# First half's image tokens as rows in two tiles of 98, and the first four batches by groups of two

## The diff under test

Image tokens of batches 0 to 3 are handled as rows after the coordinates: two tiles (n = 0, 1) of 98 tokens on the partitions, features along the columns. Coordinates, squared spinors and a row of ones stay feature-major in `coord_spin` and are the stationary side of a product that gives manifold rows with K0 in column 128. Means and variances of rows come from `bn_stats` and `bn_aggr` on DVE. Gamma and the centering are folded into `w_tokens`, beta and the output bias into `b_tokens`. Products with the identity turn tiles from rows to columns and back. q and k of all batches are made by groups of two batches (354 columns), text and image together. Image tokens of batches 4 to 7 stay feature-major, use two banks, and all but their embedding, coordinates and manifold product now follow `scores(0)`. Loads of the patches and of `w_patch` are split in two, the parameters in three; `position` is made on the chip; `h_beta`, `decay_pair` and part of `decay_keys` move between DVE, POOL and ACT. `WARM_UPS` goes from 10 to 6.

New helpers on PE (`ident` is the 128 x 128 identity, TILE = 98, SPLIT = 3):

```diff
+            def bias_row():
+                pe.wait_ge(ident_ready, 2)
+                mm(bank(AV, D, slice(ONE_ROW, CODE_ROWS)), P("b_embed"), ident[:], start=True, stop=True)...
+            def fuse_token_weights():
+                pe.wait_ge(w_gamma_ready, 1)
+                mm(bank(POST_Y, D), center, w_gamma[:], start=True, stop=True).then_inc(w_tokens_done, 1)
+            def fuse_token_bias():
...
+                mm(bank(AV, D, slice(0, TILE)), beta_rows[:], P("tok_out"), start=True, stop=False)
+                mm(bank(AV, D, slice(0, TILE)), out_bias_rows[:], ident[:], start=False, stop=True)...
+            def turn_x(n):
+                mm(rows_place(n, 0), tile(x_tok, n), ident[:], start=True, stop=True).then_inc(x_turned, 1)
+            def manifold_rows(n):
...
+                mm(rows_place(n, 1, D + 1), tile(coord_spin, n), w_manifold[:], start=True, stop=True)...
+            def turn_enhanced(n):
+                mm(cols_place(n, 0), enh_rows[:, n, :], ident[0:TILE, 0:TILE], start=True, stop=True)...
+            def project_rows(n):
+                mm(rows_place(n, 1), enh_cols[:, n, :], w_tokens[:], start=True, stop=True)...
+            def turn_h(n):
+                mm(cols_place(n, 1), h_rows[:, n, :], ident[0:TILE, 0:TILE], start=True, stop=True)...
+            def turn_rows(n):
+                mm(cols_place(n, 0), x_rows[:, n, :], ident[0:TILE, 0:TILE], start=True, stop=True)...
+            def project_qk(g):
...
+                mm(bank(QK_BANKS[g][0]), qkv[:, 0:D], gcols(xn, g), start=True, stop=True).then_inc(q_done, 1)
...
+                mm(bank(QK_BANKS[g][1]), qkv[:, D:2 * D], gcols(xn, g), start=True, stop=True).then_inc(k_done, 1)
```

On DVE (the ACT steps between them copy `enh_cols` and raise the variances to the power -1/2 by Ln and Exp):

```diff
+            def enhance_rows(n):
+                dve.scalar_tensor_tensor(out=enh_rows[:, n, :], in0=rows_place(n, 1),
+                                         scalar=bank(ROW_BANKS[n][1], 1, slice(0, TILE), at=D), in1=x_rows[:, n, :],
+                                         op0=ALU.mult, op1=ALU.add).then_inc(enh_rows_ready, 1)
+            def enh_stats(n):
+                dve.bn_stats(row_sums[:, 0, n, :], enh_rows[:, n, :]).then_inc(enh_summed, 1)
+                dve.wait_ge(enh_summed, n + 1)
+                dve.bn_aggr(row_stats[:, 0, n, :], row_sums[:, 0, n, :]).then_inc(enh_stats_ready, 1)
+            def token_rows(n):
+                dve.scalar_tensor_tensor(out=h_rows[:, n, :], in0=rows_place(n, 1), scalar=row_rstd[:, 0, 1, n:n + 1],
+                                         in1=b_tokens[:], op0=ALU.mult, op1=ALU.add).then_inc(h_rows_ready, 1)
+            def normalize_rows(n):
+                dve.tensor_scalar(x_rows[:, n, :], h_rows[:, n, :], row_stats[:, 1, n, 0:1], row_rstd[:, 1, 1, n:n + 1],
+                                  ALU.subtract, ALU.mult).then_inc(rows_normed, 1)
+            def keep_image(n):
+                dve.tensor_copy(images_of(xn, PER * n, PER), by_image(cols_place(n, 0))).then_inc(xn_image_ready, 1)
```

The order of PE's work:

```diff
             keep_warm(WARM_UPS, POST_Y)
-            pe.wait_ge(patch_w_loaded, 16)
-            embed(0, 0, PATCH_CHUNKS)
-            coordinates(0)
-            manifolds(0)
-            center_set(TEXT_A)
-            tok_center(0)
-            variance_set(TEXT_A)
-            tok_variance(0)
-            embed(1, 0, PATCH_CHUNKS)
-            tok_project(0)
-            project_q(TEXT_A)
-            center_set(IMG_A)
-            coordinates(1)
-            project_k(TEXT_A)
-            variance_set(IMG_A)
-            manifolds(1)
-            project_q(IMG_A)
-            project_k(IMG_A)
-            values(0)
-            tok_center(1)
-            center_set(TEXT_B)
-            tok_variance(1)
-            variance_set(TEXT_B)
-            tok_project(1)
-            scores(0)
-            center_set(IMG_B)
-            project_q(TEXT_B)
-            project_k(TEXT_B)
-            variance_set(IMG_B)
-            values(1)
+            embed(0, 0, SPLIT)
+            bias_row()
+            embed(0, SPLIT, PATCH_CHUNKS)
+            center_text(0)
+            coordinates(0)
+            turn_x(0)
+            turn_x(1)
+            fuse_token_weights()
+            manifold_rows(0)
+            manifold_rows(1)
+            variance_text(0)
+            turn_enhanced(0)
+            turn_enhanced(1)
+            fuse_token_bias()
+            project_rows(0)
+            project_rows(1)
+            center_text(1)
+            turn_h(0)
+            embed(1, 0, 2)
+            turn_rows(0)
+            turn_h(1)
+            turn_rows(1)
+            variance_text(1)
+            project_qk(0)
+            embed(1, 2, PATCH_CHUNKS)
+            coordinates(1)
+            project_qk(1)
+            manifolds()
+            scores(0)
+            tok_center()
+            values(0)
+            tok_variance()
+            values(1)
             scores(1)
             denominators(0)
             attend(0)
-            project_q(IMG_B)
-            project_k(IMG_B)
+            tok_project()
+            img_center()
             values(2)
+            img_variance()
             scores(2)
+            center_text(2)
+            center_text(3)
             denominators(1)
             attend(1)
+            variance_text(2)
+            variance_text(3)
             values(3)
             scores(3)
+            project_qk(2)
+            attend(2)
+            project_qk(3)
+            values(4)
             project_out(0)
-            attend(2)
-            values(4)
             variance_out(0)
             scores(4)
```

The order of DVE's work in the attention loop, up to the masks of batch 4:

```diff
+            enhance()
+            mask(0)
             projection_bias()
             add_value_bias(0)
             running_sums(0)
             running_sums(1)
-            mask(0)
-            normalize_set(IMG_B)
+            elu_q(1)
+            pair_queries(1)
+            elu_k(1)
             add_value_bias(1)
+            mask(1)
+            tok_normalize()
+            tokens_out()
+            divide(0)
+            add_value_bias(2)
             running_sums(2)
             running_sums(3)
-            mask(1)
-            elu_q(TEXT_B)
-            divide(0)
-            add_value_bias(2)
-            pair_queries(TEXT_B)
-            elu_k(TEXT_B)
+            projection_weights()
+            img_normalize()
             mask(2)
-            elu_q(IMG_B)
+            normalize_text(2)
             divide(1)
             add_value_bias(3)
-            pair_queries(IMG_B)
-            elu_k(IMG_B)
+            normalize_text(3)
             mask(3)
-            decay_keys(IMG_B)
+            elu_q(2)
+            pair_queries(2)
+            elu_k(2)
+            elu_q(3)
+            elu_k(3)
+            pair_queries(3)
             running_sums(4)
             running_sums(5)
             divide(2)
             add_value_bias(4)
             residual(0)
             mask(4)
```

The loads (SP queue, then ACT queue):

```diff
-            sp.dma_start(patch_w[:], w_patch).then_inc(patch_w_loaded, 16)
+            sp.dma_start(patch_w[:, 0:SPLIT, :], w_patch[:, 0:SPLIT, :]).then_inc(patch_w_loaded[0], 16)
             sp.dma_start(prm[:, 0:EARLY_COLS], params[:, 0:EARLY_COLS]).then_inc(early_params_loaded, 16)
-            sp.dma_start(patch_in[:, 1, :, :], patches[:, 1, :, :]).then_inc(patches_loaded[1], 16)
-            sp.dma_start(prm[:, EARLY_COLS:PARAM_COLS], ...
+            sp.dma_start(patch_w[:, SPLIT:PATCH_CHUNKS, :], ...
+            sp.dma_start(prm[:, EARLY_COLS:MID_COLS], ...
+            sp.dma_start(patch_in[:, 1, SPLIT:PATCH_CHUNKS, :], ...
+            sp.dma_start(prm[:, MID_COLS:LOADED_COLS], ...
...
-            nc.scalar.dma_start(patch_in[:, 0, :, :], patches[:, 0, :, :]).then_inc(patches_loaded[0], 16)
+            for c in range(2):
+                part = slice(c * SPLIT, (c + 1) * SPLIT)
+                nc.scalar.dma_start(patch_in[:, 0, part, :], ...
             nc.scalar.dma_start(text of batches 0 to 3) ...
+            nc.scalar.dma_start(patch_in[:, 1, 0:SPLIT, :], ...
             nc.scalar.dma_start(text of batches 4 to 7) ...
```

More of the change, by code:

```diff
@@ L88, in build @@
         x_tok = sb("x_tok", [128, 2, TOK_HALF])
-        coord_spin = sb("coord_spin", [128, 2, TOK_HALF])
-        manifold, x_enh, tok_sq, tok_log, tok_rstd, tok_n = [patch_in[:, :, n, :] for n in range(PATCH_CHUNKS)]
-        h = sb("h", [128, COLS])
+        coord_spin = sb("coord_spin", [CODE_ROWS, 2, TOK_HALF])
+        manifold, x_enh, tok_sq, tok_log, tok_rstd, tok_n = [patch_in[:, 1, n, :] for n in range(PATCH_CHUNKS)]
+        h_img, img_sq, img_rstd = [patch_in[:, 0, n, :] for n in range(3)]
+        ident = sb("ident", [128, 128])
+        mean_tab = sb("mean_tab", [128, 128])
+        w_manifold = sb("w_manifold", [CODE_ROWS, D + 1])
+        spinor_ones = sb("spinor_ones", [CODES, D])
+        beta_rows = sb("beta_rows", [128, TILE])
+        out_bias_rows = sb("out_bias_rows", [128, TILE])
+        w_gamma = sb("w_gamma", [128, D])
+        w_tokens = sb("w_tokens", [128, D])
```

(179 more changed lines are left out.)

542 lines of the change are left out of this document (304 added, 238 removed).

## What the kernel has to compute

```python
x = patches @ W_patch + b_patch + pos_embed               # 8 x 49 tokens, 768 -> 128
coords = x @ W_coord + b_coord                            # 8 wide
spinor = x @ W_spinor + b_spinor                          # 4 wide
K0 = sum(spinor * spinor, axis=-1)
x_enh = (coords @ W_embed + b_embed) * K0[..., None] + x
tokens = layernorm(x_enh) * ln_gamma + ln_beta            # over the 128 features
h = concatenate([tokens @ W_out + b_out, txt], axis=1)    # 8 x 177 x 128
q, k, v = split(layernorm(h) @ W_qkv + b_qkv)             # 8 heads of 16
q, k = (elu(q) + 1) / 4 * lam**idx, (elu(k) + 1) * lam**-idx
att = cumulative linear attention of q, k, v, divided by q . cumsum(k)
h = h + layernorm(att @ W_out + b_out) * ln_g + ln_b
h = h + moe_ffn(layernorm(h))      # softmax-pooled tokens choose 2 of 8 experts for each batch
```

## Baseline

| | before |
|---|---|
| median of 3 runs | 123.34 us (123.27 to 123.41) |
| profiled execution, its own time | 122.99 us |
| its span in the trace | 121.1 us |
| mean granted TensorE clock | 0.997 |
| PE busy | 106.1 us (88%) |
| PEld busy | 82.5 us (68%) |
| DVE busy | 67.6 us (56%) |
| ACT busy | 76.4 us (63%) |
| POOL busy | 44.2 us (37%) |

### One profiled run, no edit

One profiled execution on the slowest core, in us unless ns is written; L12 is line 12 of the kernel. 1 busy time (PEld: TensorE's weight loads), 2 busy tenths in 40 slices (PEclk: granted clock), 3 DMA queues, 4 the chain that ended last, 5 costly groups with the idle time before them and its releaser, 6 DMA issues.

```text
span 121.1 us, 2472 instructions
## 1 busy us (share of the span) xinstructions
PE 106.1 (88%) x842; PEld 82.5 (68%) x842; DVE 67.6 (56%) x209; ACT 76.4 (63%) x185; POOL 44.2 (37%) x58
## 2 busy tenths in 40 slices
PE   5976899686999989996998978988899999999990
PEld 5964666534666665664565546667799999999980
DVE  5022566977498998587555985759464151112121
ACT  2102579855997537647674569954996777667730
POOL 2003006004935957070403079284640995100000
PEclk9999999999999999999999999999999999999998
DMA  3995989500000000000000000000000010010000
GB/s 70 390 411 168 315 381 479 218 0 5 0 5 5 0 0 0 5 0 0 5 0 0 0 0 3 8 0 0 0 30 0 30 35 0 30 33 0 30 30 30
DMA packets 3083, 8.22 MB, mean 68 GB/s; under 512 B 256, under 2 KB 2304, under 8 KB 2944
## 3 DMA queue, kind: packets, MB, share of 16 engines
q1 hardware_dynamic: 1872, 6.96, 15.0%
q10 hardware_dynamic: 1200, 1.13, 2.9%
HBM read 7.36 MB, written 0.72 MB: 67 GB/s over the span
## 4 chain that ended last, share of the span: by engine, by line
PE 56%; ACT 18%; DVE 11%; DMA 5%; issue 4%; POOL 4%; DVEq 0%
PE ps L1083 56%; DMA patch_in<-patches 5%; DVE q_pair L801 2%; ACT hid_slots L632 2%; DVE score_bias L902 2%; ACT qk_sum L621 1%; POOL s_all L418 1%; DVE score_neg_max L898 1%; POOL s_all L420 1%; ACT L686 1%; ACT L678 1%; DVE k_seq L808 1%; POOL k_dec L395 1%; ACT q_seq L504 1%; ACT sq L611 1%
## 5 line engine op out<-in xcount | busy, mean ns | idle before, releaser
L455 POOL COPY w_slots<-expert_w 128x1029 f32 x8 | 8.5, 1094 | 10.0 <-issue 5.6
L1083 PE MATMUL ps<-hid_slots,w_slots 128*128 128x177 f32 x64 | 11.1, 315 | 0.9 <-ACT hid_slots L632 0.9
L418 POOL TENSOR_SCALAR_AFFINE_SELECT s_all<-s_all 128x256 f32<-128x256 f32 x16 | 7.0, 459 | 12.3 <-ACT s_all L580 12.3
L1083 PEld LDWEIGHTS ps<-hid_slots,w_slots 128*128 128x128 f32 x64 | 9.9, 190 | 2.0 <-issue 1.1
L1083 PE MATMUL ps<-sq,prm 128*128 128x354 f32 (+2 forms) x24 | 9.9, 495 | 1.3 <-ACT sq L607 0.7
L632 ACT ACTIVATE hid_slots<-ps,w_slots 128x177 f32<-128x177 f32 x32 | 10.4, 418 | 1.0 <-PE ps L1083 1.0
L1083 PE MATMUL ps<-k_sum,w_slots 128*128 128x177 f32 x64 | 10.8, 315 | 0.0
L1047 DVE SCALAR_TENSOR_TENSOR rden<-eo_slots,gate_all,acc_sb 128x177 f32<-128x177 f32 x8 | 3.9, 485 | 11.4 <-ACT eo_slots L693 11.4
L1083 PE MATMUL ps<-q_pair,k_dec 32*128 32x98 f32 (+1 forms) x128 | 8.6, 380 | 1.8 <-ACT sq L599 1.2
L1083 PEld LDWEIGHTS ps<-k_sum,w_slots 128*128 128x128 f32 x64 | 9.9, 190 | 0.3
L580 ACT ACTIVATE s_all<-ps 128x904 f32<-128x904 f32 x8 | 7.4, 922 | 4.1 <-PE ps L1083 4.1
(11 more groups left out here) (142 smaller groups left out, 245.6 us busy)
## 6 DMA issues: line engine op xcount, KB each, us to landing
expert_w<-experts SPq DMA_DIRECT2D x1, 4116.0 KB, 12.4
out<-rden SPq DMA_DIRECT2D x8, 88.5 KB, 1.7
prm<-params SPq DMA_DIRECT2D x1, 645.0 KB, 8.7
patch_in<-patches ACTq DMA_DIRECT2D x1, 588.0 KB, 5.6
patch_in<-patches SPq DMA_DIRECT2D x1, 588.0 KB, 7.2
h<-text ACTq DMA_DIRECT2D x2, 256.0 KB, 10.0
patch_w<-w_patch SPq DMA_DIRECT2D x1, 384.0 KB, 5.4
prm<-params SPq DMA_DIRECT2D x1, 351.5 KB, 6.1
```

The source lines that it names most:

```text
L418: nc.gpsimd.affine_select(low[:, j], low[:, j], [[0, 2], [1, LO]], ALU.is_ge, 0.0, base=0, channel_multiplier=-1).then_inc(late_masked, 1)
L455: nc.gpsimd.tensor_copy(w_fix[u % 8], expert_w[:, bass.ds(e, 1), :].rearrange("p a n -> p (a n)"))\
L1083: return nc.tensor.matmul(*args, **kw)
```

## Measured

New time over old: 1.127, so slower.

The changed kernel takes 139.28 us (median of six executions, 138.15 to 143.66) against 123.31 us before, the median of as many: 16.0 us longer, ratio 1.127 with an interval of 1.122 to 1.132. Medians are of all executions, ratios of the fast ones alone, those within 1.5% of the kernel's quickest. The profiled execution took 140.79 us with a span of 138.8 us; the granted clocks of the six lie between 0.916 (143.66 us) and 0.975 (138.15 us).

A forecast was written before the change was run, and what follows sets the result against it. The prediction took short PE, ACT and DVE steps to bound the kernel up to 28.89 us, then PE; -1.0 (split loads) - 1.8 (idle time filled) + 1.6 (added PE work) = -1.2 us gave 122.1 us, range 119.3 to 124.9 us.

The forecast's parts named there:

- PE sets the pace behind scores(0), so its idle time and its work make the sum: From 28.89 us on PE sets the pace: busy 18.62 of 19.40 us from 34.0 to 53.4 us.
- the term of -1.8 us for idle time filled by work between the batches: From 20.0 to 28.9 us: earlier first scores, with second-half work between batches, fill 1.8 of PE's 2.57 us idle time.
- scores(0) at about 25.5 us, 3.4 us earlier: Start of the attention: first scores at about 25.5 us, 3.4 us earlier, but mostly repaid by products moved behind it.
- Split loads let half of the embedding run earlier, 1.0 us: Front part: half the embedding runs before the last patches land, worth at most half of 2.24 us, taken as 1.0 us.
- About 4 us of products move behind scores(0), where PE has no room: Attention: about 4 us of the second half's products move behind scores(0), where PE has no room, mostly repaying its earlier start.
- The strongest way to the other side: DVE then holds PE up, scores(4) 1.5 us later, 124.8 us: Ahead of batch 4: some 5 us more DVE work holds PE up, scores(4) 1.5 us later, about 124.8 us; slower: 0.35.
- The new products cost 1.6 us more than they replace: PE: row-form products and records, plus four for fused weights and biases, replace seven 196 wide; about 1.6 us more work.

## Review

### Why the prediction missed

The change made the kernel 16.0 us slower, 139.28 against 123.31 us; forecast was a gain of 1.2 us, 122.1 us. The main cause: the second half's token chain and text norms and, on ACT and DVE, the q and k of batches 2 and 3 were moved between the first batches of the attention, where steps that the next batch needed then stood behind others in the queues of ACT, POOL and DVE. PE stood still there for 9.4 us instead of 0.8 us, and its granted clock fell to 0.87. From the first product of `scores(0)` to that of `scores(5)` the profiled execution took 39.3 us instead of 21.2 us; what follows took 71.04 instead of 71.05 us.

How the 16.0 us divide, as far as runs show it, each run on top of the one before (products of ones are products that nothing reads, put into PE's idle time):

- **Order in the queues of ACT, POOL and DVE, 6.5 us.** With PE's order untouched and only a few steps of the other three engines exchanged, the same work took 132.81 us. At equal clocks it is 4.8 to 6.0 us: 138.15 us at a granted clock of 0.975 against a median of 132.12 us at 0.974, and, both at 1.000 with products of ones (27 and 15), 135.8 against 131.0 us. The places were exchanged together, none alone. A step that the next batch needed stood behind steps that waited for something later: the reciprocal of the denominators behind the second half's text on ACT, the product of sums of batches 4 and 5 behind the masks of batch 4 on POOL, and, behind 1.3 us of weight preparation on DVE, the image tokens' normalization, whose bank the text's centering needs. The Trainium skill says in "PSUM — Partial Sum Buffer", section "Engine vs sequencer instructions", that the queues of ScalarE, VectorE and GpSimdE are strict first in, first out; the trace agrees, as ACT read the denominators, ready from 46.76 us, at 49.98 us, behind the text's steps that had been issued first.
- **TensorE's clock, 1.8 us on top of that.** Products of ones took the kernel with the new queue order from 132.81 to 131.02 us (1.8 us less), with a granted clock of 1.00. In the changed kernel as it stood they gave 2.6 us (136.72 us); the two of its executions at a clock of 1.000 took 135.8 and 135.9 us, 3.4 us less than the changed kernel's median.
- **The token chain of batches 4 to 7, 2.4 us**, once queues and clock are mended: 128.66 us without its centering, variance, output product and first layer norm. Without them in the changed kernel as it stood, the median gained nothing (139.36 us): the profiled execution ran at half clock from 27.9 to 42.1 us, and PE's longest waits (2.6, 2.0 and 1.9 us) were not on this chain. At a like clock, 0.949 and 0.950, single executions took 137.0 against 139.0 and 139.6 us.
- **5.4 us are left** between 128.66 and 123.31 us (5.7 us to the 122.93 us that the kernel before took beside this run). No run shows what they are. In the trace the work lies unevenly: without products of ones PE has about 2.5 and 3.1 us of work in the first two steps of the loop, where it had 4.0 and 4.1 us before, and 5.4 and 6.8 us in the third and fourth, where it had 3.4 and 4.0 us. The third now holds the second half's text norms, the fourth its q and k products, which before stood in the first two. These two steps are 6.3 us longer than before (14.0 against 7.7 us).

Point by point:

- *PE sets the pace behind scores(0), so its idle time and its work make the sum.* This is the step that failed. PE was busy 20.4 of 21.2 us there before, and the sum took for granted that the loop stays packed when work is put into it. It does not: PE idled 9.4 of 39.3 us. So the term of -1.8 us for idle time filled by work between the batches failed: ahead of `scores(0)` PE's idle time went from 6.1 to 5.5 us, and in the loop behind it from 0.8 to 9.4 us. How packed the loop is depends on the order in the engines' queues and not on PE's load alone, as the 6.5 us of the exchanged steps show. The row that says how busy an engine is holds for the order in which it was measured.
- *scores(0) at about 25.5 us, 3.4 us earlier.* It came at 28.44 us. In the three kernels with products of ones it came at 25.5, 26.1 and 26.5 us, at a clock of 1.00 up to there: about right for a full clock, but the step left out that a chain of short steps lets PE idle. In the changed kernel PE was busy 0.71 of 2.00 us from 14 to 16 us, and from 16.0 to 22.9 us its clock was 0.51.
- *Split loads let half of the embedding run earlier, 1.0 us.* The first half of it did start earlier, at 5.00 instead of 6.55 us, but the second half waited for the second part of `w_patch`, and the embedding ended at 8.85 us, against 8.79 us before. In the six other kernels with these loads it ended between 8.06 and 9.07 us. This term gave nothing in the changed kernel.
- *About 4 us of products move behind scores(0), where PE has no room.* Right in kind. With the new queue order and products of ones, at full clock, PE's work between `scores(0)` and `scores(5)` is 25.2 us (27.95 less 2.7 us of products of ones) against 20.4 us: 4.9 us more. What it left out is that the idle time beside it grows from 0.8 to 7.5 us (32.73 - 25.2, products of ones counted as idle time) even so. Together that is 11.6 us, of which the earlier start repays 3.4 us; 8.2 us are left, and this kernel's span is 8.1 us longer than that of the one before (129.2 against 121.1 us).
- *The strongest way to the other side: DVE then holds PE up, scores(4) 1.5 us later, 124.8 us.* The place was right, the size and the mechanism were not. `scores(4)` came 13.9 us later (58.89 against 44.95 us). DVE's load ahead of `scores(4)` grew by the 5 us forecast (18.9 against 13.8 us from `scores(0)` on), but DVE was not full: 23.7 of 39.3 us over the loop. By the waits shown, PE was held in turn by ACT, DVE and POOL and not by DVE's load.
- *The new products cost 1.6 us more than they replace.* About right: over the whole execution PE is busy 102.5 us without products of ones (112.7 less 10.2 us, in the kernel with the new queue order and products of ones at full clock) against 100.5 us before (106.1 less 5.6 us), some 2 us more. Beside the rest this is small.

### What to carry to other kernels

When work is moved into a stretch that is packed, do not add it to the busiest engine's sum only: for each step of the old loop ask what now stands ahead of it in its own engine's queue, and when that is ready. Such a wait shows in the trace as idle time ending on a step whose inputs had long been there; exchanging a few lines can be worth more than leaving out work (6.5 us here, against 2.4 us for a whole chain). Where PE waits in short pieces, look at the granted clock of the stretch that follows, and judge the removal of work only at an equal clock: here a kernel with less work had the same median, its clock being lower, and one of its executions was 2 us faster at a like clock.

### What the runs showed of the hardware

The clock fell to half after waits that were each short: between 12.8 and 16.0 us of the changed kernel the longest idle time ahead of a product was 1.2 us. With the new queue order, 15 products of ones, which nothing reads, in PE's waits ahead of the first batches and between them made the kernel faster, 132.81 to 131.02 us, and its granted clock was 1.00.

A DVE step took longer while POOL worked beside it. The same operation, `q_pair` from 354 columns twice, in the changed kernel and in the one with the new queue order (timelines):

```profile
34.04 1.07 POOL L496 TENSOR_TENSOR qk_sum<-q_seq,k_sum 128x354 f32<-128x354 f32 x1 [2.11 <-DVE k_sum L1010]
...
34.42 1.44 DVE L993 TENSOR_TENSOR q_pair<-q_seq,decay_pair 128x708 f32<-128x708 f32 x1
```

```profile
33.21 0.93 POOL L496 TENSOR_TENSOR qk_sum<-q_seq,k_sum 128x354 f32<-128x354 f32 x1 [2.28 <-DVE k_sum L1010]
...
34.63 0.90 DVE L993 TENSOR_TENSOR q_pair<-q_seq,decay_pair 128x708 f32<-128x708 f32 x1
```

Beside POOL's product of sums it took 1.44 us, behind it 0.90 us; POOL's step itself took 1.07 and 0.93 us. That two engines shared something is inferred from these times; no run was made for it.
